# A stack of two normalized 1x1 convolutions: dividing the input statistics between two engines in another proportion, and interleaving them otherwise

## The chip, the cores and the metric

One Trainium2 chip, eight cores, one image of the batch on each; nothing passes between the cores. The metric is the time of one execution on the device, in microseconds, of the slowest core. The engines are called by their rows in the profile: PE (matmuls), PEld (its weight loads), DVE (vector), ACT (scalar), POOL (GpSimd) and SP, which issues the transfers.

## The reference

```
def _gn(v, G=32, eps=1e-5):
    g = v.reshape(B_, H_, W_, G, C_ // G)
    m = jnp.mean(g, axis=(1, 2, 4), keepdims=True)
    s = jnp.var(g, axis=(1, 2, 4), keepdims=True)
    return ((g - m) / jnp.sqrt(s + eps)).reshape(v.shape)

x = x + tanh(einsum('btsd,do->btso', _gn(x), W0) + b0)
x = x + tanh(einsum('btsd,do->btso', _gn(x), W1) + b1)
```

x is float32 of shape (8, 64, 128, 512), each W is 512x512. The norm is a group norm: 32 groups of 16 channels, each over the whole image. So no product of a layer can be finished before the whole image has been seen by the statistics.

## The kernel before

**Layout.** A core holds its image in `ring`: four channel tiles k of 128 channels, each in 16 chunks c of 512 tokens (a transfer of 256 KB each). The transfers are issued tile by tile: 16 chunks of tile 0, then the weights of tile 0, then tile 1, and so on; the input takes about the first sixth of the span. A "unit" u is a chunk in a layer: units 0 to 15 in the first layer, 16 to 31 in the second.

**Products in three parts.** Float32 is split into a high and a low half: for an item (u, k), a helper `high(u, k)` makes the high half of the centred x (on ACT, for ten early items on POOL), `low(u, k)` on DVE subtracts it from x to make the low half. `split_w` (ACT) and `low_w` (DVE) do the same for the weights, scaled by 1/std. PE multiplies lo*hi, hi*lo and hi*hi: 12 matmuls for an item (4 outputs o of 3 each). PE waits for the low half of the item, for the low half of its weights (`w_lo_ready`; in two goes, the columns of output 0 and then the rest), and where an item opens an accumulator bank, for the reader of what stood there.

**Early items.** While the input still comes, PE works on the tiles that are there, in the order EARLY_ITEMS: (0,0) (1,0) (2,0) (3,0) (4,0) (3,1) (4,1) (5,0) (5,1) (6,0) (6,1) (5,2) (6,2) (7,0) (7,1) (7,2) (6,3) (7,3), and then the rest of units 5, 4, 3, 2, 1, 0 (the resumed items: (5,3) (4,2) (4,3) (3,2) (3,3) (2,1) (2,2) (2,3) (1,1) ...). Units 0 to 5 can't be finished then, so `keep_part(u)` on ACT copies their four partial sums out of the banks; later `merge(u)` on DVE adds them to the rest. Unit 3 needs the banks of unit 1, so PE's item (3,0) waits for `keep_part(1)`. In the same way (1,1) waits for `merge(3)`.

**Input statistics.** Of a tile's 16 chunks, ACT takes six (`SUMMED`, chunks 1 to 6): it waits until all of them are there and then sums them twice in `sum_input(k, 0)` and `sum_input(k, 1)`, the terms and their squares, each one instruction over 3072 elements. DVE counts the ten others one by one (`input_stats`, line 807), chunk 0 and 7 to 15; before the last two of them `summed_part` takes in ACT's sums. `normalization` (lines 841 to 866) turns both into mean and variance of the groups ("moments"), after which come POOL's `invert` (1/std), the high and low halves of the weights, and the items of that tile.

**Order.** Every engine executes its list in the order written out by hand. PE's first instructions are 15 warming matmuls (line 511), which wait for a copy that ACT makes behind the two sums of tile 0.

Of the kernel before, what the change touches and what calls it, by code (L numbers as in the profile page):

```python
# [5 lines left out]
F32 = mybir.dt.float32  # L6
F32R = mybir.dt.float32r
ALU = mybir.AluOpType
# [51 lines left out]
POOL_HIGHS = [(2, 0), (3, 0), (4, 0), (5, 0), (5, 1), (6, 0), (6, 1), (7, 0), (7, 1), (7, 2)]  # L60
POOL_UNITS = (*RESUMED[2:], *range(CHUNKS - 4, CHUNKS))

SUMMED = range(1, 7)
SUMMED_TOKENS = len(SUMMED) * CHUNK
COUNTED = [c for c in range(CHUNKS) if c not in SUMMED]


SHARED = (20, 24, 28)
# [35 lines left out]
def preact_conv_stack(nc, x, w, b, out):  # L104
# [23 lines left out]
    with ExitStack() as ctx:  # L128
# [38 lines left out]

        with nc.sbuf_tensor("input_stats", [P, KT, len(COUNTED) * BN + BN // 2], F32) as input_stats_tile:  # L170
            pass
        stats = [input_stats_tile, sb("sum_stats", [P, KT, CHUNKS * BN])]
        minus_rstd = sb("minus_rstd", [P, KT])
# [8 lines left out]
        group_moments = sb("group_moments", [P, GROUPS_IN_Q, 2])  # L182
        spread = sb("spread", [P, 2, GROUPS_IN_Q, PER_GROUP])
        moments = sb("moments", [P, KT, 2, Q])
        unused_terms = sb("unused_terms", [P, SUMMED_TOKENS], mybir.dt.uint8)
        var_eps = sb("var_eps", [P, LAYERS, KT])
        rstd = sb("rstd", [P, LAYERS, KT])
        power = sb("power", [P, 1])
# [245 lines left out]
        @block.gpsimd  # L434
        def _(pool):
            pool.memset(power[:, :], -0.5).then_inc(power_ready, 1)
            pool.wait_ge(power_ready, 1)

            def invert(l, k):

                pool.wait_ge(var_ready, tile(l, k) + 1)
                pool.tensor_tensor(rstd[:, l, k:k + 1], var_eps[:, l, k:k + 1], power[:, :], ALU.pow).then_inc(rstd_ready, 1)

            def add(u, o):
                c = chunk_of(u)
# [12 lines left out]
            high(2, 0)
            high(3, 0)
            high(4, 0)  # L460
            invert(0, 1)
            high(5, 0)
            pool.wait_ge(w_lo_ready, len(W_GOES) * 2)
            high(5, 1)
            high(6, 0)
            high(6, 1)
            invert(0, 2)
            pool.wait_ge(w_lo_ready, len(W_GOES) * 3)
            high(7, 0)
# [24 lines left out]
            pool.wait_ge(w_sums_ready, 1)
            w_sum(1, w_sums[:, 0], w11, ALU.subtract)
            w_sum(2, w11, w21, ALU.subtract)
            pool.wait_ge(w_sums_ready, 2)
            w_sum(3, w12, w_sums[:, 1], ALU.subtract)
            for u in SHARED:
                pool.wait_ge(steps_done, step_count[u - 2, KT - 1, 0])  # L500
                if pair(u):
                    pool.wait_ge(*sum_made(SHARED[pair(u) - 1], 1))
                for j in range(2):
                    pool.tensor_tensor(t1[:, j], ring[:, j, chunk_of(u + 1)], ring[:, j, chunk_of(u)], ALU.subtract)\  # L504
                        .then_inc(t1_ready, 1)
# [43 lines left out]
        def _(act):  # L549
            def sum_input(k, i):  # L550

                halves = ring[:, k, SUMMED.start:SUMMED.stop].rearrange("p c t -> p (c t)")

                terms = unused_terms[:, :]
                if i == 0:
                    act.wait_ge(centre_ready, k + 1)
                    for c in SUMMED:
                        act.wait_ge(x_come[k][c], 16)
                if 2 * k + i:

                    act.wait_ge(sums_ready, 2 * k + i)
                act.activation(terms, halves, (ACT.Identity, ACT.Square)[i], bias=centre[:, k, 0:1], scale=-1.0,  # L562
                               accum_out=sums[:, k, i:i + 1]).then_inc(sums_ready, 1)
# [112 lines left out]

            sum_input(0, 0)
            sum_input(0, 1)
            act.activation(x_lo(KT - 1), ring[:, 0, SUMMED.start], ACT.Copy).then_inc(warm_data, 1)  # L679
            high(0, 0)  # L680
            split_w(0, 0)
            high(1, 0)
# [13 lines left out]
            split_w(0, 2)  # L696
            high(6, 2)
            sum_input(3, 0)
            sum_input(3, 1)
            keep_part(5)  # L700
            high(6, 3)
            split_w(0, 3)
            highs((7, 3), (5, 3), (4, 2))
# [98 lines left out]
        def _(dve):  # L802
            def input_stats(k, n):

                c = COUNTED[n]
                dve.wait_ge(x_come[k][c], 16)
                dve.bn_stats(stats[0][:, k, n * BN:(n + 1) * BN], ring[:, k, c]).then_inc(stats_ready, 1)  # L807
                if n == 0:
                    dve.wait_ge(stats_ready, len(COUNTED) * k + 1)
                    dve.bn_aggr(centre[:, k], stats[0][:, k, 0:BN]).then_inc(centre_ready, 1)  # L810

            def sum_stats(u, o):
# [7 lines left out]

            def summed_part(k, between=()):

                mean, scatter = (stats[0][:, k, len(COUNTED) * BN + i:len(COUNTED) * BN + i + 1] for i in (1, 2))
                dve.wait_ge(sums_ready, 2 * (k + 1))
                dve.tensor_scalar(mean, sums[:, k, 0:1], -1.0 / SUMMED_TOKENS, centre[:, k, 0:1], ALU.mult, ALU.add)\
                    .then_inc(parts_ready, 1)
                dve.scalar_tensor_tensor(mean_sum[:, k:k + 1], sums[:, k, 0:1], -1.0 / SUMMED_TOKENS, sums[:, k, 0:1],
                                         ALU.mult, ALU.mult).then_inc(parts_ready, 1)
                then(*between)
                dve.wait_ge(parts_ready, 3 * k + 2)  # L830
                dve.tensor_tensor(scatter, sums[:, k, 1:2], mean_sum[:, k:k + 1], ALU.add).then_inc(parts_ready, 1)

            def normalization(l, k, stats_made, between):
# [4 lines left out]
                dve.wait_ge(stats_ready, stats_made)  # L838
                if l == 0:
                    dve.wait_ge(parts_ready, 3 * (k + 1))  # L840
                dve.bn_aggr(per_channel[:, 0:2], stats[l][:, k]).then_inc(group_step, 1)  # L841
                then(*between[0])

                dve.wait_ge(group_step, done + 1)
# [158 lines left out]
                    low(u + 2, k)  # L1003

            dve.memset(per_channel[:, :], 0.0).then_inc(zeros_ready, 1)
            dve.memset(stats[0][:, :, len(COUNTED) * BN:], float(SUMMED_TOKENS)).then_inc(zeros_ready, 1)
            dve.wait_ge(zeros_ready, 2)
            def lows(*items):
                for u, k in items:
                    low(u, k)  # L1010

            def count_input(k, n):
                if n == len(COUNTED) - 2:
                    summed_part(k, [(input_stats, k, n)])
                else:
                    input_stats(k, n)

            def whole_input(k, first=0):
                for n in range(first, len(COUNTED)):
                    count_input(k, n)  # L1020
                normalization(0, k, len(COUNTED) * (k + 1), [])

            whole_input(0)
            count_input(1, 0)
# [4 lines left out]
            low(2, 0)  # L1029
            count_input(1, 2)  # L1030
            low(3, 0)
            for n in (3, 4, 5, 6, 7):
                count_input(1, n)
            low(4, 0)
            whole_input(1, 8)
            count_input(2, 0)
            low(3, 1)
            low_w(0, 1)
            lows((4, 1), (5, 0), (5, 1))
            for n in (1, 2, 3, 4, 5, 6, 7):  # L1040
                count_input(2, n)
            low(6, 0)
            whole_input(2, 8)
            count_input(3, 0)
            low(6, 1)
            low(5, 2)
            low_w(0, 2)
            lows((6, 2), (7, 0))
            for n in (1, 2, 3, 4, 5):
                count_input(3, n)  # L1050
            low(7, 1)
            for n in (6, 7):
# [44 lines left out]
            for o in range(KT):  # L1097
# [9 lines left out]
                sum_stats(CHUNKS - 1, o)  # L1107
                if o == KT - 2:
                    low(CHUNKS + 1, 0)
                made = len(COUNTED) * KT + (CHUNKS - 2) * KT + 2 * (o + 1)  # L1110
                normalization(1, o, made, [])
            low(CHUNKS, 2)
            low_w(1, KT - 1)
# [91 lines left out]
```

## Time and profile before

| | |
|---|---|
| median of 3 runs (lowest to highest) | 372.23 us (371.72 to 372.32) |
| profiled execution, time of its own | 371.9 us |
| span of its slowest core (of all eight) | 370.1 us (368.5 to 370.1) |
| PE busy | 347.0 us, 94% |
| DVE busy | 317.9 us, 86% |
| ACT busy | 224.2 us, 61% |
| POOL busy | 85.7 us, 23% |
| granted PE clock | 1.0 of full (0.999 on one core) |

The time of an execution and the span of its slowest core differ by 1.8 us, which lie around the first and last instruction. PE being busy for 94% of the span says that the time is PE's work, plus what stands before its first real matmul, plus its few waits.

### The profile page before, as it was taken

The page shows a single profiled execution, that of the slowest core. Times are in us where ns is not written, and L with a number is a line of the kernel's source. Part 1 is how long each engine was busy: PE and PEld are TensorE (multiplying, and loading weights), DVE is VectorE, ACT ScalarE, POOL GpSimd, SP SyncE. Part 2 cuts the span into 40 slices and gives each one's busy share as a digit, 9 for nine tenths or more (in the row PEclk, how much of TensorE's full clock was granted, in tenths as well). Part 3 has the DMA queues.
Part 4 walks back from the last instruction along what each step waited for, and adds up shares of the span by engine and source line. Part 5 has one row for each costly group of instructions (what it writes and reads, how often), then busy time and mean ns, then how long its engine had stood idle before and what let it go on. Part 6 is the DMA issues. An engine that isn't in the chain of part 4 may idle for free.

```text
span 370.1 us, 4495 instructions; the slowest of 8 cores (368.5 to 370.1 us)
## 1 busy us (share of the span) xinstructions
PE 347.0 (94%) x1527; PEld 286.9 (78%) x1527; DVE 317.9 (86%) x555; ACT 224.2 (61%) x342; POOL 85.7 (23%) x65
## 2 busy tenths in 40 slices
PE   0098999999999999999999999999999999999996
PEld 0087878888888888888888888888888888888885
DVE  1579888899999999999378879999999999789952
ACT  0849877665678555444535376777764776486532
POOL 0041815000006980005473324300030001400000
DMA  7999999100000000000000003333063303630093
GB/s 202 304 327 286 329 286 281 31 0 0 3 0 1 2 0 1 2 0 1 2 0 0 2 0 119 110 113 115 2 220 120 115 0 134 208 114 0 2 317 137
DMA packets 19175, 35.95 MB, mean 97 GB/s; under 512 B 1616, under 2 KB 1872, under 8 KB 19152
## 3 DMA queue, kind: packets, MB, share of 16 engines
q1 hardware_dynamic: 19152, 35.66, 30.4%
q8 instruction: 12, 0.20, 0.2%
q14 instruction: 11, 0.09, 0.1%
HBM read 18.88 MB, written 16.78 MB: 96 GB/s over the span
## 4 chain that ended last, share of the span: by engine, by line
PE 85%; SPq 7%; DMA 3%; ACT 2%; DVE 1%; issue 1%; ACTq 0%
PE acc L530 28%; PE acc L532 28%; PE acc L531 28%; SPq L405 6%; DMA ring<-x 3%; ACT unused_terms L562 1%; ACT more_sums L637 1%; DVE input_stats L807 0%; SPq L411 0%; PE acc L545 0%; PE acc L544 0%; PE acc L543 0%; DVE x_parts L957 0%; ACT acc L798 0%; DVE per_channel L841 0%
## 5 line engine op out<-in xcount | busy, mean ns | idle before, releaser
L530 PE MATMUL acc<-x_parts,w_lo 128*128 128x512 f32 x436 | 169.8, 389 | 1.5 <-ACT early_sums L637 1.0
L532 PE MATMUL acc<-x_parts,w_hi 128*128 128x512 f32 x436 | 169.6, 389 | 0.0
L531 PE MATMUL acc<-x_parts,w_hi 128*128 128x512 f32 x436 | 169.6, 389 | 0.0
L583 ACT ACTIVATE x_parts<-ring,moments 128x512 fp32r<-128x512 f32 x94 | 65.2, 720 | 52.2 <-PE acc L532 38.9
L530 PEld LDWEIGHTS acc<-x_parts,w_lo 128*128 128x128 f32 x436 | 81.9, 188 | 19.1 <-DVE x_parts L957 2.3
L957 DVE SCALAR_TENSOR_TENSOR x_parts<-ring,moments,x_parts 128x512 fp32r<-128x512 f32 x104 | 86.6, 865 | 10.8 <-ACT x_parts L583 7.8
L532 PEld LDWEIGHTS acc<-x_parts,w_hi 128*128 128x128 f32 x436 | 81.9, 188 | 17.1
L531 PEld LDWEIGHTS acc<-x_parts,w_hi 128*128 128x128 f32 x436 | 81.9, 188 | 17.0
L653 ACT ACTIVATE acc<-acc,bias 128x512 f32<-128x512 f32 x63 | 40.5, 657 | 15.4 <-PE acc L532 15.0
L964 DVE TENSOR_TENSOR ring<-ring,acc 128x512 f32<-128x512 f32 x63 | 40.7, 681 | 9.5 <-ACT acc L653 9.5
L815 DVE BATCH_NORM_STATS2 sum_stats<-ring 128x6 f32<-128x512 f32 x64 | 40.6, 681 | 4.0 <-POOL ring L447 4.0
L807 DVE BATCH_NORM_STATS2 input_stats<-ring 128x6 f32<-128x512 f32 x40 | 26.0, 684 | 13.0 <-DMA ring<-x 12.9
L447 POOL TENSOR_TENSOR ring<-ring,th 128x512 f32<-128x512 f32 x20 | 27.6, 1408 | 39.7 <-ACT th L653 39.7
L504 POOL TENSOR_TENSOR t<-ring 128x512 f32<-128x512 f32 x6 | 11.6, 1947 | 80.8 <-PE acc L532 80.8
L562 ACT ACTIVATE unused_terms<-ring,centre 128x3072 uint8<-128x3072 f32 x8 | 22.9, 2862 | 3.8 <-DMA ring<-x 3.8
L511 PE MATMUL acc<-x_parts 128*128 128x512 f32 x15 | 6.3, 602 | 18.5 <-ACT x_parts L679 18.5
L511 PEld LDWEIGHTS acc<-x_parts 128*128 128x128 f32 x15 | 4.6, 318 | 19.7 <-ACT x_parts L679 18.4
L945 DVE TENSOR_TENSOR held<-acc,held 128x512 f32<-128x512 f32 x30 | 19.7, 696 | 0.1
L454 POOL TENSOR_SCALAR x_parts<-ring,moments 128x512 fp32r<-128x512 f32 x10 | 18.2, 1829 | 6.6 <-DVE w_lo L874 4.1
L530 PE MATMUL acc<-x_parts,shared_w 128*128 128x512 f32 x48 | 18.7, 389 | 0.0
L531 PE MATMUL acc<-x_parts,shared_w 128*128 128x512 f32 x48 | 18.7, 389 | 0.0
L532 PE MATMUL acc<-x_parts,shared_w 128*128 128x512 f32 x48 | 18.7, 389 | 0.0
(89 smaller groups left out, 315.1 us busy)
## 6 DMA issues: line engine op xcount, KB each, us to landing
ring<-x SPq DMA_DIRECT2D x64, 256.0 KB, 11.9
out<-ring SPq DMA_DIRECT2D x15, 1024.0 KB, 5.0
w_raw<-w SPq DMA_DIRECT2D x8, 256.0 KB, 11.4
out<-ring SPq DMA_DIRECT2D x3, 256.0 KB, 2.0
out<-ring SPq DMA_DIRECT2D x2, 128.0 KB, 1.7
bias<-b SPq DMA_DIRECT2D x1, 4.0 KB, 12.5
```

Source lines behind the costliest of these rows:

```text
L405: sp.dma_start(ring[:, k, c], x[k, c]).then_inc(x_come[k][c], 16)
L447: pool.tensor_tensor(ring[:, o, c], ring[:, o, c], th_of(u, o), ALU.add).then_inc(pool_added, 1)
L530: pe.matmul(bank, w_of(u, k, o, 1), x_hi(s), start=opens(u, k), stop=False)
L531: pe.matmul(bank, w_of(u, k, o, 0), x_lo(s), start=False, stop=False)
L532: pe.matmul(bank, w_of(u, k, o, 0), x_hi(s), start=False, stop=closes(u, k)).then_inc(steps_done, 1)
L562: act.activation(terms, halves, (ACT.Identity, ACT.Square)[i], bias=centre[:, k, 0:1], scale=-1.0, accum_out=sums[:, k, i:i + 1]).then_inc ...
L583: act.activation(x_hi(slots[u, k]), ring[:, k, chunk_of(u)], ACT.Identity, bias=moments[:, k, 0, 0:1]).then_inc(hi_ready, 1)
L653: act.activation(th_of(u, o), sums_of, ACT.Tanh, bias=bias[:, tile(layer_of(u), o):tile(layer_of(u), o) + 1]).then_inc(tanh_done, 1)
L807: dve.bn_stats(stats[0][:, k, n * BN:(n + 1) * BN], ring[:, k, c]).then_inc(stats_ready, 1)
L815: dve.bn_stats(stats[1][:, o, c * BN:(c + 1) * BN], ring[:, o, c]).then_inc(stats_ready, 1)
L957: dve.scalar_tensor_tensor(x_lo(s), ring[:, k, chunk_of(u)], moments[:, k, 0, 0:1], x_hi(s).bitcast(F32), ALU.add, ALU.subtract).then_inc( ...
L964: dve.tensor_tensor(ring[:, o, c], ring[:, o, c], th_of(u, o), ALU.add).then_inc(added, 1)
```

## The change

In the first three tiles ACT sums five chunks (1 to 5) and DVE counts eleven (0 and 6 to 15); tile 3 stays at six and ten. Three orders are changed with it: on POOL the wait for the low weights of tile 1 stands ahead of `high(5, 0)`; on ACT `keep_part(5)` stands between the two sums of tile 3; on DVE counts stand between the lows, and `low(6, 1)` stands ahead of the last counts of tile 2 and no longer behind its moments.

```
-SUMMED = range(1, 7)
-SUMMED_TOKENS = len(SUMMED) * CHUNK
-COUNTED = [c for c in range(CHUNKS) if c not in SUMMED]
+SUMMED = [range(1, end) for end in (6, 6, 6, 7)]
+SUMMED_TOKENS = [len(chunks) * CHUNK for chunks in SUMMED]
+COUNTED = [[c for c in range(CHUNKS) if c not in chunks] for chunks in SUMMED]
+COUNTED_UP_TO = [sum(map(len, COUNTED[:k])) for k in range(KT + 1)]
...
             invert(0, 1)
+            pool.wait_ge(w_lo_ready, len(W_GOES) * 2)
             high(5, 0)
-            pool.wait_ge(w_lo_ready, len(W_GOES) * 2)
             high(5, 1)
...
             sum_input(3, 0)
+            keep_part(5)
             sum_input(3, 1)
-            keep_part(5)
             high(6, 3)
...
-            dve.memset(stats[0][:, :, len(COUNTED) * BN:], float(SUMMED_TOKENS)).then_inc(zeros_ready, 1)
+            for k in range(KT):
+                dve.memset(stats[0][:, k, len(COUNTED[k]) * BN:len(COUNTED[k]) * BN + BN // 2], float(SUMMED_TOKENS[k]))\
+                    .then_inc(zeros_ready, 1)
...
             low(3, 0)
-            for n in (3, 4, 5, 6, 7):
+            for n in (3, 4, 5):
                 count_input(1, n)
             low(4, 0)
+            for n in (6, 7):
+                count_input(1, n)
             whole_input(1, 8)
             count_input(2, 0)
             low(3, 1)
             low_w(0, 1)
-            lows((4, 1), (5, 0), (5, 1))
-            for n in (1, 2, 3, 4, 5, 6, 7):
+            lows((4, 1), (5, 0))
+            for n in (1, 2):
+                count_input(2, n)
+            low(5, 1)
+            for n in (3, 4, 5, 6, 7):
                 count_input(2, n)
             low(6, 0)
+            low(6, 1)
             whole_input(2, 8)
             count_input(3, 0)
-            low(6, 1)
             low(5, 2)
             low_w(0, 2)
-            lows((6, 2), (7, 0))
-            for n in (1, 2, 3, 4, 5):
+            low(6, 2)
+            for n in (1, 2):
+                count_input(3, n)
+            low(7, 0)
+            for n in (3, 4, 5):
                 count_input(3, n)
             low(7, 1)
```

The instructions as they stand on two engines, at the places of which the prediction speaks. First DVE, from the low weights of tile 1 to the aggregate that opens tile 2's moments, before (BN_STATS are counts, line 957 the lows, line 825 the first step of `summed_part`):

```order
L874 SCALAR_TENSOR_TENSOR w_lo<-w_raw,rstd,w_hi 128x384
L957 SCALAR_TENSOR_TENSOR x_parts<-ring,moments,x_parts 128x512 x3
L807 BN_STATS input_stats<-ring 128x6 x7
L957 SCALAR_TENSOR_TENSOR x_parts<-ring,moments,x_parts 128x512
L825 TENSOR_SCALAR input_stats<-sums,centre 128x1
L827 SCALAR_TENSOR_TENSOR mean_sum<-sums 128x1
L807 BN_STATS input_stats<-ring 128x6
L831 TENSOR_TENSOR input_stats<-sums,mean_sum 128x1
L807 BN_STATS input_stats<-ring 128x6
L841 BN_AGGR per_channel<-input_stats 128x2
```

The same stretch of DVE in the changed kernel, whose line numbers are one or two higher:

```order
L876 SCALAR_TENSOR_TENSOR w_lo<-w_raw,rstd,w_hi 128x384
L959 SCALAR_TENSOR_TENSOR x_parts<-ring,moments,x_parts 128x512 x2
L808 BN_STATS input_stats<-ring 128x6 x2
L959 SCALAR_TENSOR_TENSOR x_parts<-ring,moments,x_parts 128x512
L808 BN_STATS input_stats<-ring 128x6 x5
L959 SCALAR_TENSOR_TENSOR x_parts<-ring,moments,x_parts 128x512 x2
L808 BN_STATS input_stats<-ring 128x6
L826 TENSOR_SCALAR input_stats<-sums,centre 128x1
L828 SCALAR_TENSOR_TENSOR mean_sum<-sums 128x1
L808 BN_STATS input_stats<-ring 128x6
L832 TENSOR_TENSOR input_stats<-sums,mean_sum 128x1
L808 BN_STATS input_stats<-ring 128x6
```

Ahead of the aggregate there is one count and one low more (`low(6, 1)`), and the third low, `low(5, 1)`, has two counts ahead of it.

Then ACT, from the weights of tile 2 to those of tile 3, before (line 562 the sums, line 637 the four copies of `keep_part(5)`):

```order
L570 ACTIVATE w_hi<-w_raw,rstd 128x384
L583 ACTIVATE x_parts<-ring,moments 128x512 [waits steps_done,mean_ready]
L562 ACTIVATE unused_terms,sums<-ring,centre 128x3072 [waits x_come3_4,x_come3_5,x_come3_3,x_come3_6,x_come3_2,sums_ready,x_come3_1,centre_ready]
L562 ACTIVATE unused_terms,sums<-ring,centre 128x3072 [waits sums_ready]
L637 ACTIVATE late_sums<-acc 128x512 [waits steps_done] x4
L583 ACTIVATE x_parts<-ring,moments 128x512 [waits steps_done,mean_ready]
```

And in the changed kernel:

```order
L571 ACTIVATE w_hi<-w_raw,rstd 128x384
L584 ACTIVATE x_parts<-ring,moments 128x512 [waits steps_done,mean_ready]
L563 ACTIVATE unused_terms,sums<-ring,centre 128x3072 [waits x_come3_4,x_come3_5,x_come3_3,x_come3_6,x_come3_2,sums_ready,x_come3_1,centre_ready]
L638 ACTIVATE late_sums<-acc 128x512 [waits steps_done] x4
L563 ACTIVATE unused_terms,sums<-ring,centre 128x3072 [waits sums_ready]
L584 ACTIVATE x_parts<-ring,moments 128x512 [waits steps_done,mean_ready]
```

The copies, each of which waits for PE, have come between the two sums, so the second sum now waits for them.

## Rows read from the trace of the kernel before

**Rows 1.** The page: the span, and two of its costliest groups.
```profile
span 370.1 us, 4495 instructions; the slowest of 8 cores (368.5 to 370.1 us)
...
L530 PE MATMUL acc<-x_parts,w_lo 128*128 128x512 f32 x436 | 169.8, 389 | 1.5 <-ACT early_sums L637 1.0
...
L583 ACT ACTIVATE x_parts<-ring,moments 128x512 fp32r<-128x512 f32 x94 | 65.2, 720 | 52.2 <-PE acc L532 38.9
```

**Rows 2.** PE in order of time: start, duration, what, [idle before, releaser].
```profile
18.45 6.29 PE L511 MATMUL acc<-x_parts 128*128 128x512 f32 x15 [18.45 <-ACT x_parts L679]
24.58 0.39 PE L530 MATMUL acc<-x_parts,w_lo 128*128 128x512 f32 x1
...
33.93 0.47 PE L530 MATMUL acc<-x_parts,w_lo 128*128 128x512 f32 x1 [1.03 <-ACT early_sums L637]
...
36.77 0.39 PE L530 MATMUL acc<-x_parts,w_lo 128*128 128x512 f32 x1
...
53.73 0.50 PE L530 MATMUL acc<-x_parts,w_lo 128*128 128x512 f32 x1 [0.48 <-DVE x_parts L957]
...
56.58 0.39 PE L530 MATMUL acc<-x_parts,w_lo 128*128 128x512 f32 x1
...
97.38 0.39 PE L530 MATMUL acc<-x_parts,w_lo 128*128 128x512 f32 x1
```

**Rows 3.** ACT in order of time, from the first sum to tile 3.
```profile
10.65 1.28 ACT L562 ACT_TABLE_LOAD   x1 [10.65 <-DMA ring<-x]
11.95 2.86 ACT L562 ACTIVATE unused_terms<-ring,centre 128x3072 uint8<-128x3072 f32 x1
...
17.79 0.61 ACT L679 ACTIVATE x_parts<-ring 128x512 fp32r<-128x512 f32 x1
21.36 0.72 ACT L583 ACTIVATE x_parts<-ring,moments 128x512 fp32r<-128x512 f32 x1 [2.96 <-DVE moments L863]
...
25.57 2.86 ACT L562 ACTIVATE unused_terms<-ring,centre 128x3072 uint8<-128x3072 f32 x1 [1.73 <-DMA ring<-x]
...
33.18 2.08 ACT L637 ACTIVATE early_sums<-acc 128x512 f32<-128x512 f32 x4
...
60.81 2.04 ACT L637 ACTIVATE late_sums<-acc 128x512 f32<-128x512 f32 x4
```

**Rows 4.** DVE in order of time, tiles 0 to 3 and one merge.
```profile
17.91 0.21 DVE L825 TENSOR_SCALAR input_stats<-sums,centre 128x1 f32<-128x1 f32 x1 [0.82 <-ACT unused_terms L562]
...
26.75 0.69 DVE L807 BATCH_NORM_STATS2 input_stats<-ring 128x6 f32<-128x512 f32 x1 [2.13 <-DMA ring<-x]
...
32.10 0.69 DVE L807 BATCH_NORM_STATS2 input_stats<-ring 128x6 f32<-128x512 f32 x1 [0.36 <-DMA ring<-x]
...
34.94 0.44 DVE L841 BATCH_NORM_AGGREGATE per_channel<-input_stats 128x2 f32<-128x63 f32 x1
...
38.77 0.87 DVE L874 SCALAR_TENSOR_TENSOR w_lo<-w_raw,rstd,w_hi 128x128 fp32r<-128x128 f32 x2
...
48.60 0.21 DVE L825 TENSOR_SCALAR input_stats<-sums,centre 128x1 f32<-128x1 f32 x1 [0.68 <-ACT unused_terms L562]
...
57.27 1.17 DVE L957 SCALAR_TENSOR_TENSOR x_parts<-ring,moments,x_parts 128x512 fp32r<-128x512 f32 x1 [1.48 <-POOL x_parts L454]
58.36 3.06 DVE L807 BATCH_NORM_STATS2 input_stats<-ring 128x6 f32<-128x512 f32 x5
...
65.41 0.44 DVE L841 BATCH_NORM_AGGREGATE per_channel<-input_stats 128x2 f32<-128x63 f32 x1
...
95.78 2.48 DVE L971 TENSOR_TENSOR more_sums<-acc,more_sums 128x512 f32<-128x512 f32 x4
```

**Rows 5.** POOL in order of time, three of its high halves.
```profile
37.62 1.57 POOL L454 TENSOR_SCALAR x_parts<-ring,moments 128x512 fp32r<-128x512 f32 x1
39.85 2.47 POOL L454 TENSOR_SCALAR x_parts<-ring,moments 128x512 fp32r<-128x512 f32 x1 [0.66 <-PE acc L532]
...
45.26 1.57 POOL L454 TENSOR_SCALAR x_parts<-ring,moments 128x512 fp32r<-128x512 f32 x1 [0.73 <-PE acc L532]
```

More of the change, by code:

```diff
@@ L166, in preact_conv_stack @@
         bias = sb("bias", [P, LAYERS * KT])
-        with nc.sbuf_tensor("input_stats", [P, KT, len(COUNTED) * BN + BN // 2], F32) as input_stats_tile:
+        with nc.sbuf_tensor("input_stats", [P, KT, max(map(len, COUNTED)) * BN + BN // 2], F32) as input_stats_tile:
             pass
@@ L184, in preact_conv_stack @@
         moments = sb("moments", [P, KT, 2, Q])
-        unused_terms = sb("unused_terms", [P, SUMMED_TOKENS], mybir.dt.uint8)
+        unused_terms = sb("unused_terms", [P, max(SUMMED_TOKENS)], mybir.dt.uint8)
         var_eps = sb("var_eps", [P, LAYERS, KT])
@@ L550, in sum_input @@
             def sum_input(k, i):
-                halves = ring[:, k, SUMMED.start:SUMMED.stop].rearrange("p c t -> p (c t)")
-                terms = unused_terms[:, :]
+                halves = ring[:, k, SUMMED[k].start:SUMMED[k].stop].rearrange("p c t -> p (c t)")
+                terms = unused_terms[:, 0:SUMMED_TOKENS[k]]
                 if i == 0:
                     act.wait_ge(centre_ready, k + 1)
-                    for c in SUMMED:
+                    for c in SUMMED[k]:
                         act.wait_ge(x_come[k][c], 16)
@@ L678, in _ @@
             sum_input(0, 1)
-            act.activation(x_lo(KT - 1), ring[:, 0, SUMMED.start], ACT.Copy).then_inc(warm_data, 1)
+            act.activation(x_lo(KT - 1), ring[:, 0, SUMMED[0].start], ACT.Copy).then_inc(warm_data, 1)
             high(0, 0)
@@ L803, in input_stats @@
             def input_stats(k, n):
-                c = COUNTED[n]
+                c = COUNTED[k][n]
                 dve.wait_ge(x_come[k][c], 16)
@@ L808, in input_stats @@
                 if n == 0:
-                    dve.wait_ge(stats_ready, len(COUNTED) * k + 1)
+                    dve.wait_ge(stats_ready, COUNTED_UP_TO[k] + 1)
                     dve.bn_aggr(centre[:, k], stats[0][:, k, 0:BN]).then_inc(centre_ready, 1)
@@ L821, in summed_part @@
             def summed_part(k, between=()):
-                mean, scatter = (stats[0][:, k, len(COUNTED) * BN + i:len(COUNTED) * BN + i + 1] for i in (1, 2))
+                mean, scatter = (stats[0][:, k, len(COUNTED[k]) * BN + i:len(COUNTED[k]) * BN + i + 1] for i in (1, 2))
                 dve.wait_ge(sums_ready, 2 * (k + 1))
-                dve.tensor_scalar(mean, sums[:, k, 0:1], -1.0 / SUMMED_TOKENS, centre[:, k, 0:1], ALU.mult, ALU.add)\
+                dve.tensor_scalar(mean, sums[:, k, 0:1], -1.0 / SUMMED_TOKENS[k], centre[:, k, 0:1], ALU.mult, ALU.add)\
                     .then_inc(parts_ready, 1)
-                dve.scalar_tensor_tensor(mean_sum[:, k:k + 1], sums[:, k, 0:1], -1.0 / SUMMED_TOKENS, sums[:, k, 0:1],
+                dve.scalar_tensor_tensor(mean_sum[:, k:k + 1], sums[:, k, 0:1], -1.0 / SUMMED_TOKENS[k], sums[:, k, 0:1],
                                          ALU.mult, ALU.mult).then_inc(parts_ready, 1)
@@ L840, in normalization @@
                     dve.wait_ge(parts_ready, 3 * (k + 1))
-                dve.bn_aggr(per_channel[:, 0:2], stats[l][:, k]).then_inc(group_step, 1)
+                done_stats = stats[l][:, k] if l else stats[l][:, k, 0:len(COUNTED[k]) * BN + BN // 2]
+                dve.bn_aggr(per_channel[:, 0:2], done_stats).then_inc(group_step, 1)
                 then(*between[0])
@@ L1005, in _ @@
             dve.memset(per_channel[:, :], 0.0).then_inc(zeros_ready, 1)
[L1006 to L1007 removed]
+            for k in range(KT):
+                dve.memset(stats[0][:, k, len(COUNTED[k]) * BN:len(COUNTED[k]) * BN + BN // 2], float(SUMMED_TOKENS[k]))\
+                    .then_inc(zeros_ready, 1)
+            dve.wait_ge(zeros_ready, 1 + KT)
             def lows(*items):
@@ L1012, in count_input @@
             def count_input(k, n):
-                if n == len(COUNTED) - 2:
+                if n == len(COUNTED[k]) - 2:
                     summed_part(k, [(input_stats, k, n)])
@@ L1018, in whole_input @@
             def whole_input(k, first=0):
-                for n in range(first, len(COUNTED)):
+                for n in range(first, len(COUNTED[k])):
                     count_input(k, n)
-                normalization(0, k, len(COUNTED) * (k + 1), [])
+                normalization(0, k, COUNTED_UP_TO[k + 1], [])
             whole_input(0)
@@ L1109, in _ @@
                     low(CHUNKS + 1, 0)
-                made = len(COUNTED) * KT + (CHUNKS - 2) * KT + 2 * (o + 1)
+                made = COUNTED_UP_TO[KT] + (CHUNKS - 2) * KT + 2 * (o + 1)
                 normalization(1, o, made, [])
```

## The prediction, made before the changed kernel ran

> **What bounds the kernel now.** I read the page first. The span of the slowest core is 370.1 us, and in PE's costliest group the idle time is only 1.5 us [rows 1]. So once PE has begun it hardly stops, and the time is: the moment of its first real matmul, plus its work, which the change leaves alone, plus its few waits. Then PE in order of time: it warms from 18.45, the first real matmul is at 24.58, and there are two waits, 1.03 us ahead of item (3,0) at 33.93 and 0.48 us ahead of (6,1) at 53.73 [rows 2]. From (5,2) at 56.58 to (1,1) at 97.38 lie 15 items, so an item costs 40.80/15 = 2.72 us [rows 2]. Against that measure the waits cost more than their brackets: without a wait (3,0) would stand at 24.58 + 3 x 2.72 = 32.74, so 1.19 us are lost before it, and it takes 2.84 itself (36.77 - 33.93), 0.12 too much: 1.3 in all. (6,1) would stand at 36.77 + 6 x 2.72 = 53.09, 0.64 are lost before it and 0.13 in it (56.58 - 53.73 = 2.85): 0.77 in all. Every microsecond by which PE stands earlier at 97 us should be one off the end, if nobody is late for it afterwards; there ACT waits for PE and not PE for it, 38.9 us in all [rows 1].
>
> What ends last at the two waits: at (3,0) it is the copies of `keep_part(1)` on ACT, which begin at 33.18 behind the second sum of tile 1; PE starts 0.75 after they begin [rows 2, 3]. At (6,1) it is `low(6, 1)`, which DVE does only after the moments of tile 2.
>
> **Item by item: up to (3,0).** The first sum of tile 1 starts at 25.57, after 1.73 us of waiting for chunk 6 [rows 3]. DVE's waits for single chunks give the pace of arrival: chunk 7 at 26.75, chunk 13 at 32.10, 5.35/6 = 0.89 us each [rows 4]. With chunk 5 as the last one needed the sum starts about 0.8 to 0.9 us earlier, at 24.7 to 24.8; ACT was free at 25.57 - 1.73 = 23.84, so nothing else holds it. A sum over 3072 elements takes 2.86 us, an ACT instruction of the same kind over 512 takes 0.72 [rows 3]: (2.86 - 0.72)/5 = 0.43 us less for each sum, 0.86 for two. `keep_part(1)` thus starts 0.85 + 0.86 = 1.7 us earlier at best; I take 1.6, which puts (3,0) at 33.93 - 1.6 = 32.3. For this (3,0)'s three forerunners must have begun by 32.3 - 8.16 = 24.1, half a microsecond earlier than now. They will have: in tile 0 the same two savings (0.89 and 0.86) move the warming from 18.45 to about 16.8, it takes 6.29, so it ends at 23.1 [rows 2]; and DVE, which waited 0.82 us for the sums at 17.91 [rows 4], loses that wait, though the arrival of chunks 14 and 15 may leave it only part of that. The gain at the start and the gain at (3,0) don't add up: (3,0) is held by ACT, and the start only has to be early enough. **Term 1: -1.6 us at (3,0).** Bounds: -0.9 (the two shorter sums alone) to -1.75.
>
> **(3,1).** It now stands at 36.77 + 2.72 = 39.49 and would be wanted at 37.9. Its weights' low half was done at 38.77 + 0.87 = 39.64, needed 0.68 after the item's start, at 40.17: 0.5 us to spare. It follows from the aggregate at 34.94 [rows 4]. What moves that aggregate: DVE lost 2.13 us waiting for chunk 7 of tile 1 [rows 4]; now the eleventh count (0.61 us: five in 3.06 [rows 4]) is chunk 6, which fills that hole and costs nothing, and the lows interleave with chunks as they come. After chunk 13 at 32.10 two more must land, by the pace at 33.9; count and aggregate then begin at 34.5. So the aggregate comes 0.4 to 0.7 earlier, not 1.6. POOL's `high(5, 0)` no longer runs during the halves of tile 1 (it began at 37.62, ahead of the weights [rows 5]), which frees the lows from its company; I give that 0.3. So the weights are ready at 38.6 to 38.9, wanted at 38.6: (3,1) is held by 0.1 or 0.2 at most. I keep -1.5 behind it.
>
> **Tile 2 and (6,1).** DVE has one count (0.61) and one low (about 0.7) more ahead of the aggregate. Covers: it waited 0.68 us for ACT's sums at 48.60 [rows 4], which now come about 1.7 earlier, and the whole stretch starts 0.4 to 0.7 earlier. That is 1.1 to 1.4 against 1.3: the moments of tile 2 come when they came. They have room: `low(5, 2)` and the weights behind them no longer stand behind `low(6, 1)`. And `low(6, 1)` is done some 6 us earlier, so the wait at (6,1) goes. **Term 2: -0.77 us.** Without term 2's cover, moments later by 1.3, nothing is lost either, since 0.7 come back at once.
>
> **Tile 3 and what caps the sum.** -1.5 and -0.77 would be -2.3 at (5,2). The statistics of tile 3 don't come so much earlier. DVE waited 1.48 us for POOL's `high(7, 0)` at 57.27 [rows 4]; now it makes two counts (1.22) there. Its next aggregate, at 65.41, thus comes about 1.1 earlier, if the sums are there: the second sum ended just before 60.81; with the four copies (2.04) ahead of it it ends at 62.9 [rows 3], and DVE wants it at 63.8 - 1.1 = 62.7. So 1.0 to 1.1. After that DVE has a full list up to `merge(3)`, whose first of four is done at 95.78 + 0.62 = 96.4, while PE wants it at 97.38 [rows 2, 4]: 1.0 us to spare. PE can gain at most 1.05 + 1.0 = 2.0 at (1,1). Moving `keep_part(5)` costs nothing beside that and is needed: its first copy was done at about 61.4, for item (7,0) at 56.58 + 2 x 2.72 = 62.0, which now comes at about 59.9. **Sum: -2.0 us.** The aggregates over one count more, and four memsets for one at the start, are hidden or below 0.05.
>
> The profiled execution took 371.9 us, 1.8 more than its span; 371.9 - 2.0 = 369.9. The median of the three runs is 0.3 above that execution, so the forecast for a median is 372.2 - 2.0 = **370.2 us**.
>
> **Rivals.**
> *A cap in tile 3 (0.22).* If the sums or the chunks hold the last moments of the first layer where they are, only the 1.0 us of room before (1,1) is left: -1.0, 371.2 us. For it: two things are put ahead of those moments, and the copies wait for PE. Against it: the 1.48 us of DVE's wait lie open.
> *It does nothing (0.12).* The eleven counts give back on DVE what ACT saves, in each tile; the input, not an engine, then ends each tile's statistics. The weights of tile 1 would stay at 39.64 and (3,1) gain at most the 0.5 us they have to spare; with tile 3 also late and slower cores elsewhere, -0.4 or less: 371.8 us. Against it: that DVE waited 2.13 us for chunks where the new count goes.
> *Slower: POOL holds DVE (0.06).* `high(5, 0)` now begins behind the weights of tile 1, at about 38.7 and not 37.62, and four highs of POOL stand ahead of `low(6, 1)`, which itself now stands ahead of tile 2's moments. At 1.57 us each the last is done at 45.0, at 2.47 each [rows 5] at 48.6; DVE comes to it at about 46.6. So at 2.47 the moments of tile 2 come 1.3 us later than now, PE waits about 1 us at (5,2), and -1.4 is left. Slower than before by 0.8 it would get at about 3.0 us each, with the moments some 3.5 us late: 373.0 us. For it speaks that one high took 2.47 beside DVE's lows and another 1.57 [rows 5]. By the Trainium skill (SBUF — State Buffer, "Who interferes with whom") a DVE instruction with two SBUF inputs, as the lows are, and a GpSimd instruction that reads SBUF exclude each other for a whole instruction. By that rule a low of about 0.7 us adds as much to a high, 1.57 + 0.7 = 2.3, near the 2.47 of the trace; the counts, with one input, add nothing, and these now fill more of the stretch.
>
> **Chances.** The forecast 0.60 (its own range 369.5 to 370.8), the cap 0.22, nothing 0.12, slower 0.06. The range is 369.5 to 371.5: it takes in the cap, and leaves out most of the last two. Its lower end is term 1 at -1.75 and term 2 whole, with the cap of (1,1) missed by a little, -2.7. A measurement of this kernel can tell about 0.2%, 0.74 us, from no change. Faster by more than that are the forecast and the cap: 0.82; within it 0.12; slower 0.06.
>
> **What would show it.** PE's first real matmul at 23.0 to 23.6; a wait ahead of (3,0) that stays, at about 1 us, with (3,0) at 32.3; no wait at (6,1); the sums at 2.43 us; tile 1's aggregate at 34.2 to 34.5, tile 2's at about 50.2, tile 3's at 64.3; (1,1) at 95.4, with perhaps a short wait for `merge(3)`. The prediction is wrong if the last moments don't move, if `low(5, 0)` or `low(6, 1)` waits long for POOL, or if another core, with later chunks, becomes the slowest.

## The result and the profile after

| | before | changed |
|---|---|---|
| median of 14 runs | 372.03 us | 370.66 us |
| ratio, 95% interval | | 0.9963 (0.9951 to 0.9976) |
| profiled execution | 371.9 us | 370.05 us |
| spans of its cores | 368.5 to 370.1 us | 367.6 to 368.3 us |

The changed kernel is faster by 1.4 us (0.9 to 1.8); 2.0 was forecast, and 370.2 us. In some executions the cores of a die run at a lower granted clock and the time is longer; the ratio is taken from the executions without that, and the mean spans further down from the cores at full clock alone. In this execution the eight cores also stand closer together than before; in a later one of the same kernel (`after_third`) they lie between 367.2 and 369.4 us.

The page of the changed kernel, now of its core 4, the slowest: its span and the two groups of [rows 1]. Line numbers are one or two higher than before:

```profile
span 368.3 us, 4499 instructions; the slowest of 8 cores (367.6 to 368.3 us)
...
L531 PE MATMUL acc<-x_parts,w_lo 128*128 128x512 f32 x436 | 169.9, 390 | 2.5 <-DVE w_lo L876 1.4
...
L584 ACT ACTIVATE x_parts<-ring,moments 128x512 fp32r<-128x512 f32 x94 | 64.9, 717 | 55.8 <-PE acc L533 39.0
```

The 2.5 us of this page can't be set against the 1.5 of [rows 1], which are of core 5: on core 5 the same group now waits 0.9 us, 0.6 of them for DVE's low weights and 0.3 for ACT. On core 4 1.4 of the 2.5 stand ahead of the very first real matmul. PE does begin earlier. On core 5, the slowest one before (PE in order of time, as [rows 2]):

```profile
core 5 of [0, 1, 2, 3, 4, 5, 6, 7], span 368.0 us
16.93 6.22 PE L512 MATMUL acc<-x_parts 128*128 128x512 f32 x15 [16.93 <-ACT x_parts L680]
23.07 0.47 PE L531 MATMUL acc<-x_parts,w_lo 128*128 128x512 f32 x1
...
31.80 0.47 PE L531 MATMUL acc<-x_parts,w_lo 128*128 128x512 f32 x1 [0.32 <-ACT early_sums L638]
...
38.14 0.47 PE L531 MATMUL acc<-x_parts,w_lo 128*128 128x512 f32 x1 [0.61 <-DVE w_lo L876]
```

(3,0) stands at 31.80, 2.1 us earlier than the 33.93 of [rows 2]. But a new wait stands ahead of (3,1), at 38.14. Of the wait ahead of (6,1) nothing is left, and none follows up to 110 us, ahead of (1,1) neither. Two other cores show the new wait at its longest:

```profile
core 0 of [0, 1, 2, 3, 4, 5, 6, 7], span 368.0 us
38.15 0.47 PE L531 MATMUL acc<-x_parts,w_lo 128*128 128x512 f32 x1 [1.00 <-DVE w_lo L876]
```

```profile
core 6 of [0, 1, 2, 3, 4, 5, 6, 7], span 368.2 us
38.34 0.47 PE L531 MATMUL acc<-x_parts,w_lo 128*128 128x512 f32 x1 [1.18 <-DVE w_lo L876]
```

Six of the eight cores have it (0.54 to 1.18 us). The two others, whose (3,0) was later, don't; but (3,1) stands at 37.7 to 38.4 us on all eight. ACT on core 5, the first sum of tile 0, the warming copy, the first sum of tile 1 and the copies of `keep_part(1)` (as [rows 3]):

```profile
11.29 2.43 ACT L563 ACTIVATE unused_terms<-ring,centre 128x2560 uint8<-128x2560 f32 x1
...
16.27 0.61 ACT L680 ACTIVATE x_parts<-ring 128x512 fp32r<-128x512 f32 x1
...
24.29 2.43 ACT L563 ACTIVATE unused_terms<-ring,centre 128x2560 uint8<-128x2560 f32 x1 [0.77 <-DMA ring<-x]
...
31.05 2.08 ACT L638 ACTIVATE early_sums<-acc 128x512 f32<-128x512 f32 x4
```

A sum is 0.43 us shorter (2.86 before, 2.43 now), as worked out. And DVE on core 5, from the wait for chunk 6 of tile 1 to the weights of tile 1, and the aggregates of tiles 2 and 3 (as [rows 4]):

```profile
24.97 0.70 DVE L808 BATCH_NORM_STATS2 input_stats<-ring 128x6 f32<-128x512 f32 x1 [0.66 <-DMA ring<-x]
25.78 1.18 DVE L959 SCALAR_TENSOR_TENSOR x_parts<-ring,moments,x_parts 128x512 fp32r<-128x512 f32 x1
26.88 0.68 DVE L808 BATCH_NORM_STATS2 input_stats<-ring 128x6 f32<-128x512 f32 x1
27.48 1.02 DVE L959 SCALAR_TENSOR_TENSOR x_parts<-ring,moments,x_parts 128x512 fp32r<-128x512 f32 x1
...
34.21 0.47 DVE L843 BATCH_NORM_AGGREGATE per_channel<-input_stats 128x2 f32<-128x69 f32 x1
...
37.01 0.72 DVE L959 SCALAR_TENSOR_TENSOR x_parts<-ring,moments,x_parts 128x512 fp32r<-128x512 f32 x1
37.65 0.94 DVE L876 SCALAR_TENSOR_TENSOR w_lo<-w_raw,rstd,w_hi 128x128 fp32r<-128x128 f32 x2
...
40.81 1.17 DVE L959 SCALAR_TENSOR_TENSOR x_parts<-ring,moments,x_parts 128x512 fp32r<-128x512 f32 x1 [1.47 <-POOL x_parts L455]
...
50.21 0.47 DVE L843 BATCH_NORM_AGGREGATE per_channel<-input_stats 128x2 f32<-128x69 f32 x1
...
63.76 0.44 DVE L843 BATCH_NORM_AGGREGATE per_channel<-input_stats 128x2 f32<-128x63 f32 x1
```

The rows from 24.97 to the aggregate at 34.21 have no wait of their own beyond the 0.66 us for the chunk. The two lows made while POOL makes its highs took 1.18 and 1.02 us, others 0.72 to 0.75.

Two more cores show what this stretch hangs on. First core 6 of the changed kernel: the aggregate of tile 0, `low(2, 0)`, the aggregate of tile 1.

```profile
core 6 of [0, 1, 2, 3, 4, 5, 6, 7], span 368.2 us
19.36 0.47 DVE L843 BATCH_NORM_AGGREGATE per_channel<-input_stats 128x2 f32<-128x69 f32 x1
...
25.99 1.17 DVE L959 SCALAR_TENSOR_TENSOR x_parts<-ring,moments,x_parts 128x512 fp32r<-128x512 f32 x1 [0.68 <-POOL x_parts L455]
...
34.41 0.47 DVE L843 BATCH_NORM_AGGREGATE per_channel<-input_stats 128x2 f32<-128x69 f32 x1
```

And the same three on core 0 of the kernel before:

```profile
core 0 of [0, 1, 2, 3, 4, 5, 6, 7], span 369.3 us
19.20 0.44 DVE L841 BATCH_NORM_AGGREGATE per_channel<-input_stats 128x2 f32<-128x63 f32 x1
...
25.81 1.17 DVE L957 SCALAR_TENSOR_TENSOR x_parts<-ring,moments,x_parts 128x512 fp32r<-128x512 f32 x1
...
33.85 0.44 DVE L841 BATCH_NORM_AGGREGATE per_channel<-input_stats 128x2 f32<-128x63 f32 x1
```

Core 6 hardly waits for chunk 6, and waits 0.68 us for POOL's `high(2, 0)` instead. The low starts 6.6 us behind tile 0's aggregate in both kernels (25.81 - 19.20 and 25.99 - 19.36), and the count behind it starts 7.7 us behind that aggregate on all eight cores of the changed kernel, though their waits for chunk 6 lie between 0.1 and 1.25 us, and on seven before. So an earlier chunk in that hole brings nothing. Behind it the list now has no wait left on any core: from aggregate to aggregate it is 15.05 to 15.07 us on all eight, where it was 14.4 to 14.8 on seven before (15.45 on core 5).

### The profile page after: what moved, and what is told of

Its sections match the earlier page's. It is cut to its first block, busy times and chain, and to the rows that moved or that the text cites. A ratio compares the mean times of both kernels' runs of the same rounds, so it can differ in the third digit from the quotient of the medians.

```text
span 368.3 us, 4499 instructions; the slowest of 8 cores (367.6 to 368.3 us)
## 1 busy us (share of the span) xinstructions
PE 345.9 (94%) x1527; PEld 285.8 (78%) x1527; DVE 320.3 (87%) x561; ACT 220.9 (60%) x342; POOL 84.5 (23%) x65
## 4 chain that ended last, share of the span: by engine, by line
PE 90%; DMA 3%; SPq 3%; ACT 2%; issue 0%; DVE 0%; ACTq 0%
PE acc L531 30%; PE acc L533 30%; PE acc L532 30%; DMA ring<-x 3%; SPq L406 3%; ACT unused_terms L563 1%; ACT early_sums L638 1%; PE acc L546 0%; PE acc L545 0%; PE acc L544 0%; SPq L412 0%; ACT acc L799 0%; DVE ring L1193 0%; ACTq L562 0%; ACTq L559 0%
## 5 line engine op out<-in xcount | busy, mean ns | idle before, releaser
L808 DVE BATCH_NORM_STATS2 input_stats<-ring 128x6 f32<-128x512 f32 x43 | 28.2, 683 | 11.8 <-DMA ring<-x 11.7
L563 ACT ACTIVATE unused_terms<-ring,centre 128x2560 uint8<-128x2560 f32 (+1 forms) x8 | 20.3, 2540 | 2.0 <-DMA ring<-x 2.0
L512 PE MATMUL acc<-x_parts 128*128 128x512 f32 x15 | 5.1, 506 | 16.8 <-ACT x_parts L680 16.8
L455 POOL TENSOR_SCALAR x_parts<-ring,moments 128x512 fp32r<-128x512 f32 x10 | 17.1, 1720 | 5.4 <-DVE w_lo L876 5.3
L512 PEld LDWEIGHTS acc<-x_parts 128*128 128x128 f32 x15 | 3.8, 259 | 17.7 <-ACT x_parts L680 16.8
```

## Experiments

What is open after this: which part brings the gain, and what holds (3,1) now, DVE's own list or the arrival of tile 1's last chunk. Each kernel was run beside the kernel before, in three groups; groups 1 and 3 ran on the same chip, group 2 on another. The spans below are means over cores at full clock (19 for `tile1_six`, 28 and 30 for `split_only` and `low61_back`, 64 to 93 for the others, 130 to 221 for before), each known to about 0.15 us, `tile1_six` to 0.35.

| group | kernel | mean span, us | against before |
|---|---|---|---|
| 1 | before | 369.07 | |
| 1 | after_again | 367.88 | -1.19 |
| 1 | split_only | 369.04 | 0.0 |
| 1 | orders_only | 368.64 | -0.4 |
| 1 | low61_back | 369.26 | +0.2 |
| 2 | before | 370.05 | |
| 2 | high20_on_act | 368.37 | -1.7 |
| 2 | tile1_six | 369.51 | -0.5 |
| 2 | pool_wait_back | 368.80 | -1.25 |
| 2 | keep5_back | 369.70 | -0.35 |
| 3 | before | 369.15 | |
| 3 | after_third | 367.88 | -1.27 |
| 3 | high20_again | 367.36 | -1.8 |
| 3 | late_count | 367.51 | -1.6 |
| 3 | tile0_six | 368.51 | -0.6 |

**after_again and after_third** are the changed kernel unedited.

> The changed kernel once more, as the measure for the others of this chip. All theories: 1.4 us faster than before (0.9963), slowest span near 368.3 us, a wait of PE ahead of (3,1) for the low weights of tile 1 on most cores, none ahead of (6,1).

> The changed kernel again, as the measure for the three others of this chip: 1.2 to 1.4 us faster than before.

Both times 1.2 to 1.3 us off the mean core; the ratios of whole times were 0.9973 (0.9942 to 1.0004) and 0.9932 (0.9901 to 0.9962). Those intervals are as wide as the effects sought, so the spans carry what follows. The changed kernel did not run in group 2: where one of that group is set against it below, this takes for granted that it gains 1.2 us on that chip too, which no run shows.

**split_only**: the proportion alone.

```diff
-            pool.wait_ge(w_lo_ready, len(W_GOES) * 2)
             high(5, 0)
+            pool.wait_ge(w_lo_ready, len(W_GOES) * 2)
...
             sum_input(3, 0)
-            keep_part(5)
             sum_input(3, 1)
+            keep_part(5)
...
             low(6, 0)
-            low(6, 1)
             whole_input(2, 8)
             count_input(3, 0)
+            low(6, 1)
             low(5, 2)
```

(The other counts and lows of DVE also stand as before, with one count more in a tile.)

> Only the new proportion, five chunks on ACT and eleven on DVE in tiles 0 to 2; all orders on POOL, ACT and DVE as before. Theory 1 (the proportion brings PE forward to tile 1, and low(6,1) behind tile 2's moments takes it back): (3,0) about 1.5 us earlier, but a wait of 1.5 to 2 us ahead of (6,1), since its low half comes at 53 to 53.7 us as before; in all 0 to -0.5 us. Theory 2 (the proportion alone carries the gain, the orders are trimmings): -1.2 us or more.

PE of core 0:

```profile
core 0 of [0, 1, 2, 3, 4, 5, 6, 7], span 368.5 us
37.90 0.47 PE L531 MATMUL acc<-x_parts,w_lo 128*128 128x512 f32 x1 [1.03 <-DVE w_lo L876]
52.22 0.50 PE L531 MATMUL acc<-x_parts,w_lo 128*128 128x512 f32 x1 [0.44 <-DVE x_parts L959]
```

No gain that can be told: theory 2 falls. Of theory 1 the size at (6,1) was off: 0.44 to 0.48 us on six cores, not 1.5 to 2, since the new wait at (3,1) had already taken its share.

**orders_only**: the new orders, six chunks on ACT everywhere.

```diff
-SUMMED = [range(1, end) for end in (6, 6, 6, 7)]
+SUMMED = [range(1, end) for end in (7, 7, 7, 7)]
```

> Only the new orders; six chunks on ACT and ten on DVE in every tile. Theory 1: (3,0) where it was (32.6 to 33.9 us by core), no wait at (6,1), in all -0.4 to -0.9 us. Theory 2: no gain. A third possibility, the orders carry everything: -1.4 us, as the changed kernel.

-0.4: theory 1's lower edge. PE of core 2, where the wait of before is the only one left:

```profile
core 2 of [0, 1, 2, 3, 4, 5, 6, 7], span 368.8 us
33.29 0.47 PE L531 MATMUL acc<-x_parts,w_lo 128*128 128x512 f32 x1 [0.64 <-ACT early_sums L638]
```

So 0.0 and -0.4 apart, -1.2 together: each part opens what the other would lose. Not all of the -0.4 need be real, as each mean is known to about 0.15.

**low61_back**: the changed kernel but for one low.

```diff
             low(6, 0)
-            low(6, 1)
             whole_input(2, 8)
             count_input(3, 0)
+            low(6, 1)
             low(5, 2)
```

> The changed kernel with low(6,1) back behind the moments of tile 2. Theory 1: PE waits ahead of (6,1) for DVE by 1 to 1.5 us on every core (it wants the item at about 51.9, and gets its low half at about 53.2), and 0.8 to 1.4 us of the 1.4 are lost. If the place of low(6,1) is worth only what the wait showed before: 0.5 to 0.8 us are lost. If it is worth nothing: as the changed kernel.

369.26 against 367.88: 1.4 us lost, the whole gain. PE of core 6:

```profile
core 6 of [0, 1, 2, 3, 4, 5, 6, 7], span 369.6 us
38.33 0.47 PE L531 MATMUL acc<-x_parts,w_lo 128*128 128x512 f32 x1 [0.92 <-DVE w_lo L876]
53.31 0.50 PE L531 MATMUL acc<-x_parts,w_lo 128*128 128x512 f32 x1 [1.13 <-DVE x_parts L959]
```

**keep5_back**: the copies behind both sums again.

```diff
             sum_input(3, 0)
-            keep_part(5)
             sum_input(3, 1)
+            keep_part(5)
```

> The changed kernel with keep_part(5) back behind the second sum of tile 3. Its first copy would be done at 61.0, and PE now wants (7,0) at 60.1: a wait of 0.7 to 1.0 us ahead of (7,0) for ACT, and as much slower than the changed kernel. If the copies' place is worth nothing: no wait and the same time.

PE of core 5; the last row is (7,0):

```profile
core 5 of [0, 1, 2, 3, 4, 5, 6, 7], span 368.9 us
31.84 0.47 PE L531 MATMUL acc<-x_parts,w_lo 128*128 128x512 f32 x1 [0.58 <-ACT early_sums L638]
...
60.72 0.47 PE L531 MATMUL acc<-x_parts,w_lo 128*128 128x512 f32 x1 [0.83 <-ACT late_sums L638]
```

All eight cores wait there, 0.79 to 1.35 us. -0.35 is left of about -1.2: with the copies in their old place the earlier PE gives about 0.9 us back. What the move costs by itself no run shows.

**tile0_six**: tile 0 in the old proportion.

```diff
-SUMMED = [range(1, end) for end in (6, 6, 6, 7)]
+SUMMED = [range(1, end) for end in (7, 6, 6, 7)]
```

> The changed kernel with tile 0 back at six chunks on ACT and ten on DVE. If tile 0's moments wait for its last chunk anyway and (3,1) is held by tile 1: the warming starts 1.5 us later and with it the first real matmul (24.0 to 24.6, not 23.0 to 23.3), (3,0) comes at 32.3 to 32.9, and it is made good at (3,1): 0 to 0.3 us slower than the changed kernel. If the earlier start is worth its whole length: 1.0 to 1.3 us slower.

0.6 us slower than the changed kernel, between the two figures that I had expected (0 to 0.3, and 1.0 to 1.3). DVE of core 5 shows why:

```profile
core 5 of [0, 1, 2, 3, 4, 5, 6, 7], span 368.8 us
18.33 0.22 DVE L826 TENSOR_SCALAR input_stats<-sums,centre 128x1 f32<-128x1 f32 x1 [1.12 <-ACT unused_terms L563]
19.91 0.44 DVE L843 BATCH_NORM_AGGREGATE per_channel<-input_stats 128x2 f32<-128x63 f32 x1
...
34.95 0.47 DVE L843 BATCH_NORM_AGGREGATE per_channel<-input_stats 128x2 f32<-128x69 f32 x1
```

Tile 0's aggregate comes at 19.91 (19.15 in the changed kernel) and tile 1's at 34.95 (34.21): a delay of 0.76 goes through DVE's list undiminished, as 0.74. On seven of the eight cores the two aggregates are 15.03 to 15.11 us apart, as in the changed kernel.

**tile1_six**: tile 1 in the old proportion.

```diff
-SUMMED = [range(1, end) for end in (6, 6, 6, 7)]
+SUMMED = [range(1, end) for end in (6, 7, 6, 7)]
```

> The changed kernel with tile 1 back at six chunks on ACT and ten on DVE (tiles 0 and 2 stay at five). If DVE's list holds (3,1): its low weights come 0.6 us earlier, but ACT's two sums are 0.86 us longer and start 0.7 later, so (3,0) moves from 31.5 back to about 32.7 and takes over; 0.2 to 0.6 us slower than the changed kernel. If the arrival of tile 1's last chunk holds it: the aggregate stays, and about 0.2 us are lost through (3,0) alone. If ACT's shorter sums in tile 1 are the whole gain: 1.2 us slower.

PE of core 2:

```profile
core 2 of [0, 1, 2, 3, 4, 5, 6, 7], span 369.1 us
33.75 0.47 PE L531 MATMUL acc<-x_parts,w_lo 128*128 128x512 f32 x1 [1.78 <-ACT early_sums L638]
```

(3,0) waits 1.1 to 1.8 us for ACT and comes at 33.0 to 35.2; (3,1) waits for nothing. -0.5 against before is left, about 0.7 less than the changed kernel gains (0.35 to 1.1): ACT's shorter sums in tile 1 are needed; whether they are the whole gain these few cores can't tell for certain.

**high20_on_act and high20_again**: the same kernel twice. The high half of (2,0) goes from POOL to ACT, and its low half into the time in which DVE waits for chunk 6.

```diff
-POOL_HIGHS = [(2, 0), (3, 0), (4, 0), (5, 0), (5, 1), (6, 0), (6, 1), (7, 0), (7, 1), (7, 2)]
+POOL_HIGHS = [(3, 0), (4, 0), (5, 0), (5, 1), (6, 0), (6, 1), (7, 0), (7, 1), (7, 2)]
...
             invert(0, 0)
-            high(2, 0)
             high(3, 0)
...
             high(1, 0)
+            high(2, 0)
             sum_input(1, 0)
...
             low(1, 0)
-            count_input(1, 1)
             low(2, 0)
+            count_input(1, 1)
```

> The changed kernel, but the high half of item (2,0) is made by ACT behind that of (1,0) and no longer by POOL, and DVE makes its low half right behind, ahead of the count of chunk 6, where it now waits for that chunk. What holds PE at (3,1) now is the question. If it is DVE's list between the moments of tiles 0 and 1: the aggregate of tile 1 comes 0.5 to 0.9 us earlier, the wait at (3,1) falls by as much, the sums of tile 1 and (3,0) come up to 0.6 later, and the kernel is 0 to 0.5 us faster than the changed one. If it is the arrival of the last chunk: aggregate and wait stay, and the kernel is 0 to 0.4 us slower.

> The kernel with the high half of (2,0) on ACT once more, beside the changed one on the same chip. If DVE's list held (3,1) and the arrival of tile 1's last chunk holds it now: that chunk is counted within 0.1 us of its landing, and the kernel is 0.2 to 0.6 us faster than the changed one. If the later sums of tile 1 on ACT cost as much as the list gives: the same time.

In the profiled execution of the changed kernel DVE counts tile 1's last chunk 0.3 to 1.4 us after it has landed; in `high20_on_act` it is 0.02 to 0.05 us on all cores, in `high20_again` 0.02 to 0.5, and up to 0.05 on five of them. DVE of core 1 of `high20_again`:

```profile
core 1 of [0, 1, 2, 3, 4, 5, 6, 7], span 367.1 us
19.15 0.47 DVE L843 BATCH_NORM_AGGREGATE per_channel<-input_stats 128x2 f32<-128x69 f32 x1
...
32.52 0.69 DVE L808 BATCH_NORM_STATS2 input_stats<-ring 128x6 f32<-128x512 f32 x1
33.25 0.47 DVE L843 BATCH_NORM_AGGREGATE per_channel<-input_stats 128x2 f32<-128x69 f32 x1
```

With tile 0's aggregate at the same 19.15 as on core 5 of the changed kernel, tile 1's comes at 33.25 and not at 34.21. DVE has the same lows and counts to do as in the changed kernel; what is gone is its wait for POOL ahead of `low(2, 0)`, which now starts 5.1 us behind tile 0's aggregate and not 6.6. So it was DVE's list, with that wait in it, that held (3,1); now the input holds it on most cores. 367.36 against 367.88 on the same chip: the mean core gains another 0.5 us, which makes it the fastest kernel here by spans. In the time of the slowest core this does not show beyond doubt: 370.08 us against 370.15, ratios 0.9951 (0.9923 to 0.9979) against 0.9932 (0.9901 to 0.9962), as an execution is as long as its slowest core. That this is the core with the latest chunks is likely, but not shown for every execution.

**late_count**: besides, DVE counts chunk 0 of tile 2 later.

```diff
             whole_input(1, 8)
-            count_input(2, 0)
             low(3, 1)
             low_w(0, 1)
+            count_input(2, 0)
```

> High half of (2,0) on ACT, and besides DVE counts chunk 0 of tile 2 behind the low weights of tile 1 and not ahead of low(3,1). If the tail behind the last chunk is what is left: low(3,1) starts 0.2 us earlier and so does (3,1), 0.1 to 0.2 us faster than without it. If ACT, which now gets the centre of tile 2 later, or noise eats it: no difference that can be told.

367.51 against 367.36: no difference that these runs can tell, as the last of the expected outcomes had it.

**pool_wait_back**: POOL's wait behind `high(5, 0)` again.

```diff
-            pool.wait_ge(w_lo_ready, len(W_GOES) * 2)
             high(5, 0)
+            pool.wait_ge(w_lo_ready, len(W_GOES) * 2)
```

> The changed kernel with POOL's wait for the low weights of tile 1 back behind high(5,0), which then runs while ACT and DVE make the first halves of tile 1. If the two engines hinder each other there: low(3,1) takes 1.0 us and not 0.72, the weights of tile 1 come 0.3 us later, (3,1) waits 0.3 longer, 0.3 us slower than the changed kernel; DVE's wait of 1.5 us for low(5,0) goes, which is worth nothing. If they don't: 0.

DVE of core 2:

```profile
core 2 of [0, 1, 2, 3, 4, 5, 6, 7], span 368.7 us
34.40 0.47 DVE L843 BATCH_NORM_AGGREGATE per_channel<-input_stats 128x2 f32<-128x69 f32 x1
...
37.20 1.14 DVE L959 SCALAR_TENSOR_TENSOR x_parts<-ring,moments,x_parts 128x512 fp32r<-128x512 f32 x1
38.26 0.87 DVE L876 SCALAR_TENSOR_TENSOR w_lo<-w_raw,rstd,w_hi 128x128 fp32r<-128x128 f32 x2
```

From the aggregate to the weights it is 3.86 us here and 3.44 in the changed kernel, because `low(3, 1)` beside POOL takes 1.14 and not 0.72. The hindrance is real, 0.4 us in place of 0.3. Its price in the span is open: -1.25 against before is what the changed kernel gains on the other chip.

## Why the prediction was right or wrong

- **The frame held.** PE's start and few waits set the time. Behind 110 us PE has no wait in either kernel on any core, and ACT waits for PE as long as before, 39.0 us (38.9 in [rows 1]). Over the eight profiled cores (1,1) came 1.06 us earlier on average, and the spans are 1.06 us shorter.
- **Term 1, -1.6 at (3,0)**, was short on the core it was worked out for: -2.1 on core 5. The sums are 0.43 us shorter, exactly as said. The start did not limit it (23.07, forecast 23.0 to 23.6).
- **The step that failed is (3,1)**: the eleventh count "fills that hole and costs nothing", so (3,1) is "held by 0.1 or 0.2 at most. I keep -1.5 behind it." The hole ahead of the count of chunk 6 or 7 was 2.13 us wide on core 5 alone, and 0.7 to 0.9 on the others. And it did not end with the chunk: behind that count stands `low(2, 0)`, which can't start before POOL's `high(2, 0)` is done, 6.6 us behind tile 0's aggregate in both kernels. The prediction doesn't speak of this wait. So the added count came on top, and the stretch from aggregate to aggregate grew from 14.4 to 14.8 us to 15.06. Tile 1's aggregate was to come 0.4 to 0.7 us earlier; it did on core 5 (34.94 to 34.21), whose chunks had come late before, and on the seven others it came 0.4 us later on average (33.7 to 34.1 before, 33.8 to 34.4 now). `tile0_six` and `high20_again` show that this stretch held (3,1).
- **Core 5 and the others.** On core 5 the sum comes out: (1,1) moved from 97.38 to 95.36, 2.02 us. On the average of the eight, (3,1) moved from 38.5 to 38.1 and not by 1.5; with 0.7 us more up to (5,2), where the wait at (6,1) is gone, that makes the 1.06 us of this pair and the 1.2 to 1.3 of the larger means. I read all terms from the slowest core and took its gain for that of the time; but another core is the slowest now (core 4, 368.3 us). The profiled execution of the changed kernel, at 370.05 us, is 1.85 us faster than that of the kernel before; it is also the fastest of its 14, and the medians lie 1.4 us apart.
- **Term 2, -0.77 at (6,1)**: the wait is gone on every core, as forecast. As an edit by itself it is worth more than its old bracket, 1.4 us, once PE is early enough to need it. The moments of tile 2 came when they came before only on core 5 (50.18 and 50.21). On the seven others their aggregate came 0.8 to 1.6 us later. PE did not wait for them; that such a delay would cost nothing the prediction had said.
- **Tile 3 and the cap.** On core 5 tile 3's aggregate came at 63.76, for 64.3 forecast, and no core waits at (1,1). The cap itself was wrong. The first part of `merge(3)` was to come about 1.05 us earlier and to leave no room; it came 2.05 us earlier on core 5 (done at 94.42, 96.47 before). On all eight cores, before and after, it is done 0.91 to 0.94 us ahead of (1,1), whether (1,1) comes at 94.95 or at 97.38. So it moves with PE, and the 1.0 us ahead of it is no room that PE could use up. That the capped sum, 2.0, is what core 5 shows is luck: without the cap the terms gave 2.3, and (3,1), at 38.14 and not at 38.0, and (6,1), with 0.67 for 0.77, took the difference.
- **The copies.** That moving `keep_part(5)` is needed is shown by `keep5_back`; that it costs nothing is not shown.
- **The slower rival.** DVE did wait 1.47 us for `high(5, 0)`; no wait for POOL ahead of `low(6, 1)` appeared. Lows beside POOL took 1.02 to 1.18 us in place of 0.72 to 0.75, but not always: `low(2, 0)` took 1.17 when it began 6.63 us behind the aggregate (core 6) and 0.79 when it began 7.02 behind it (core 4), and ended 7.80 behind it both times. So it was held up to a fixed moment, and not slowed by a constant share. By the Trainium skill's rule of whole instructions excluding each other (SBUF — State Buffer, "Who interferes with whom") a low blocked by a high of 1.57 us could have waited longer than that; the delays of 0.3 to 0.5 us seen neither prove nor exclude it, as the starts of both are not recorded finely enough here.

## What to carry to other kernels

Work out a gain on every core, or on a middling one as well as on the slowest: here the slowest one was slow by its own late transfers, and what its long waits promised was not there on the others. When an engine's wait is to be filled with more work, look at what its next instruction waits for: the one shown may hide a second that ends no earlier, as POOL's first high did here. And check how much of the list behind is still idle time: from where it has no wait left, a delay goes through undiminished. Before you set a cap by what another engine has to spare, see whether that engine's work moves with the one you make faster. And judge such edits together, since of two that open the same path in a row each may be worth nothing alone.

## What the runs showed of the hardware

A summing ACT instruction took 2.86 us over 3072 elements and 2.43 over 2560, 0.43 us less for a chunk of 512. DVE's two-input lows took 0.8 to 1.2 us in place of 0.72 while POOL worked on the same kind of tiles, and one of them ended at the same moment behind the aggregate (7.80 us) whether it began at 6.63 or at 7.02; the counts, with one input, did not change (0.68 to 0.70). The cores of one execution receive their chunks differently: the last one of tile 1 landed between 31.9 and 33.4 us in the profiled execution of the changed kernel, more than the whole gain of the change.
